# Attention with plain 64-column values, a separate output product, and a combination added up on TensorE

### What does this kernel compute?

```python
# x (128, 64, 128); ctx_1024 (128, 64, 128); fside_BxSx4_0 (128, 64, 4); H = 16, D_K = D_V = 64
def _L0_xattn_ref(queries, keys, values, boxes, Wq, bq, Wk, bk, Wv, bv, Wo, bo, Wg, bg):
    emb = box_relational_embedding(boxes)
    g = jax.nn.relu(jnp.einsum('bnmd,hd->bhnm', emb, Wg) + bg[None, :, None, None])
    q = (queries @ Wq.T + bq).reshape(b, nq, H, D_K).transpose(0, 2, 1, 3)
    k = (keys @ Wk.T + bk).reshape(b, nk, H, D_K).transpose(0, 2, 1, 3)
    v = (values @ Wv.T + bv).reshape(b, nk, H, D_V).transpose(0, 2, 1, 3)
    a = jnp.einsum('bhqd,bhkd->bhqk', q, k) / jnp.sqrt(jnp.float32(D_K))
    mn = jax.nn.softmax(jnp.log(jnp.clip(g, 1e-06, None)) + a, axis=-1)
    out = jnp.einsum('bhqk,bhkd->bqhd', mn, v).reshape(b, nq, H * D_V)
    return out @ Wo.T + bo
...
def _L0_ffn_ref(x, gate_w, bias, up_w, up_b, down_w, down_b, sw_up, sb_up, sw_down, sb_down):
    # 8 experts, each token goes to its best 2 with weights w
    combined = jnp.einsum('teh,te->th', eo * 0.1, w)
    shared = (jax.nn.gelu(xf @ sw_up + sb_up, approximate=False) @ sw_down + sb_down) * 0.1
    out = (shared + combined).reshape(b, s, h)
    return out / (jnp.max(jnp.abs(out), axis=-1, keepdims=True) + 1e-06)
...
x = x + _L0_xattn_ref(_layernorm(x, axis=-1), ctx_1024, ctx_1024, fside_BxSx4_0, ...)
x = x + _L0_ffn_ref(_layernorm(x, axis=-1), ...)
```

### Which lines change?

In attention, Wv and Wo are no longer folded. The values of a tile are mapped to 64 columns a head, in two groups instead of four. A new stage weighs each head's values with its turned probabilities in 64x64 fp32 products (32 a tile) into two ring banks; ScalarE copies these to SBUF (`heads_out`), and one product of eight 128x128 fp32 matmuls with the plain Wo makes the output. On TensorE the weighing comes before the mapping of the values, and the output product after it. In the combination the two adds on VectorE are gone: TensorE adds up the shared result and the two scaled results in PSUM through three fp32 products with the identity, and VectorE reads the sum from PSUM. The weights are laid out for this on the host. Hunks that only declare semaphores are cut.

```diff
...
@@ -121,7 +121,7 @@
     with ExitStack() as c:
         sb = lambda n, s, dt=F32: c.enter_context(nc.sbuf_tensor(n, s, dt))
         kron, ybias, identb = sb("gate_weights_spread", [P, P]), sb("out_bias", [P, P]), sb("identity_bf16", [P, P], BF16)
-        amap, bmap = sb("key_query_weight_parts", [P, 2, H * P], BF16), sb("value_map_parts", [P, 2, H * P], BF16)
+        amap, bmap = sb("key_query_weight_parts", [P, 2, H * P], BF16), sb("value_weight_parts", [P, 2, H * DK], BF16)
         raw = sb("raw_weights", [P, 4, HP, P])
         bvs, bcols, bob = sb("value_bias_spread_sb", [P, HP, P]), sb("bias_cols", [P, 3, HP]), sb("out_bias_rows", [P, P])
         box, bbox = sb("boxes", [P, 4, T]), sb("batch_boxes", [P, 8, S])
@@ -143,7 +143,7 @@
         xs, xT = sb("x_parts", [P, 2, 2, P], BF16), sb("xT_parts", [P, 2, 2, P], BF16)
         gs, fts = sb("gate_sides_tile", [P, 2, 2, 320], BF16), sb("features_turned_sb", [P, 2, 2, P])
         st6, mv, var, rs = sb("bn", [P, 2, 6]), sb("mean_var", [P, 2, 2]), sb("var_eps", [P, 2, 1]), sb("rstd", [P, 2, 1])
-        kp, vp = sb("keys_and_queries", [P, H, P]), sb("mapped_values", [P, 2, HP, P])
+        kp, vp, hv = sb("keys_and_queries", [P, H, P]), sb("values", [P, 2, HP, DK]), sb("heads_turned", [P, HP, P])
         z, mx = sb("logits", [P, 2, H, S]), sb("row_maximum", [P, H])
         total, inv = sb("exp_sums", [P, H]), sb("inverse_sums", [P, 2, H])
         pT = sb("probs_turned_sb", [P, HP, P])
@@ -153,10 +153,9 @@
         ring = [c.enter_context(nc.psum_tensor(f"ring{n}_psum", [P, K4, P], F32)) for n in range(3)]
         out_ps = c.enter_context(nc.psum_tensor("out_psum", [P, 4, P], F32))
         AO, XT, FT = out_ps[:, 0, :], out_ps[:, 1, :].bitcast(BF16).rearrange("p (k n) -> p k n", k=2), out_ps[:, 2:4, :]
-        maps = sg[:, :, :, :].rearrange("p b n m -> p (b n m)")
         yb = ring[2][:, 0, :]
         block = c.enter_context(nc.Block())
-        wv, wo = (raw[:, n, :, :] for n in range(2, 4))
+        wv, wo = raw[:, 2, :, :].rearrange("p j n -> p (j n)"), raw[:, 3, :, :]
         wkq = raw[:, 0:2, :, :].rearrange("p n j m -> p (n j m)")
         biases = bcols[:, 0:2, :].rearrange("p n j -> p (n j)")
 
@@ -287,7 +286,7 @@
             def split_ctx(t, u, i):
                 pool.wait_ge(c_ld[u], 16 * (i + 1))
                 if not early(t, 2):
-                    pool.wait_ge(vc_s, K4 * (t - 1))
+                    pool.wait_ge(vc_s, 2 * (t - 1))
                 hold(pool, w["held_pool"])
                 pool.tensor_copy(cT[:, u, 0, :], ct[:, u, :]).then_inc(ch_s, 1)
                 pool.wait_ge(ch_s, t + 1)
@@ -481,7 +480,7 @@
             dve.wait_ge(folded, 1)
             dve.tensor_tensor(ybias[:, :], yb, bob[:, :], ALU.add).then_inc(ydone, 1)
             dve.wait_ge(high, 2)
-            dve.tensor_tensor(bmap[:, 1, :], maps, bmap[:, 0, :], ALU.subtract).then_inc(low, 1)
+            dve.tensor_tensor(bmap[:, 1, :], wv, bmap[:, 0, :], ALU.subtract).then_inc(low, 1)
             clip(1)
             keys_out(0)
             fractions(1)
@@ -557,13 +556,20 @@
                 for n in range(2):
                     act.wait_ge(pT_s, 2 * t + n + 1)
                     if n == 0 and not early(t, 1):
-                        act.wait_ge(y_s, t)
+                        act.wait_ge(hc_s, t)
                     act.activation(pT[:, n * K4:(n + 1) * K4, :], ring[n][:, :, :], ACT.Copy).then_inc(pe_s, 1)
 
+            def heads_out(t):
+                act.wait_ge(hc_s, t + 1)
+                if not early(t, 1):
+                    act.wait_ge(y_s, t)
+                for n in range(2):
+                    act.activation(hv[:, n * K4:(n + 1) * K4, :], ring[n][:, :, :], ACT.Copy).then_inc(he_s, 1)
+
             def values_out(t):
-                for n in range(K4):
-                    act.wait_ge(vc_s, K4 * t + n + 1)
-                    act.activation(vp[:, n // 2, n % 2 * K4:(n % 2 + 1) * K4, :], ring[n % 3][:, :, :], ACT.Copy).then_inc(ve_s, 1)
+                for b in range(2):
+                    act.wait_ge(vc_s, 2 * t + b + 1)
+                    act.activation(vp[:, b, :, :], ring[2 * (1 - b)][:, :, :].rearrange("p k (n e) -> p (k n) e", e=DK), ACT.Copy).then_inc(ve_s, 1)
 
             act.wait_ge(cen_s, 4)
             act.activation(bturn[:, :, :], bsize[:, :, :], ACT.Ln).then_inc(turn_s, 1)
@@ -581,8 +587,8 @@
             side_high(1)
             waves(0)
             side_high(2)
-            act.wait_ge(folded, 2)
-            act.activation(bmap[:, 0, :], maps, ACT.Copy).then_inc(high, 1)
+            act.wait_ge(vld, 16)
+            act.activation(bmap[:, 0, :], wv, ACT.Copy).then_inc(high, 1)
             side_high(3)
             squares(1)
             logs(1)
@@ -602,10 +608,13 @@
                         waves(i + 1)
                     if exists(i + 2):
                         squares(i + 2)
+                if not first:
+                    heads_out(t - 1)
                 values_out(t)
 
             run_pairs(act, T, body, TAIL)
             probs_out(T - 1)
+            heads_out(T - 1)
 
         @block.tensor
         def _(pe):
@@ -616,12 +625,6 @@
             pe.wait_ge(old, 16)
             for j in range(HP):
                 mm = pe.matmul(yb, bvs[:, j, :], wo[:, j, :], start=(j == 0), stop=(j == HP - 1))
-            mm.then_inc(folded, 1)
-            pe.wait_ge(vld, 16)
-            for j in range(HP):
-                for r in range(2):
-                    n = r * HP + j
-                    mm = pe.matmul(maps[:, n * P:(n + 1) * P], wv[rows(r), j, :], wo[rows(r), j, :], start=True, stop=True)
             mm.then_inc(folded, 1)
 
             def x_turn(t, u):
@@ -658,19 +661,17 @@
                         mm = pe.matmul(out, amap[:, 1, cols], of[:, u, 0, :], start=False, stop=True)
                     mm.then_inc(kc_s, 1)
 
-            def map_values(t, u, last):
-                for n in range(K4):
-                    if n == 3:
-                        pe.wait_ge(ve_s, K4 * t + 1)
-                    elif not last:
-                        pe.wait_ge(ke_s, K4 * (t + 1) + 2 + n)
-                    b, cols = n // 2, slice(n % 2 * BANK, (n % 2 + 1) * BANK)
+            def map_values(t, u, first, last):
+                for b in range(2):
+                    if b == 0 and not last:
+                        pe.wait_ge(ke_s, K4 * (t + 2))
+                    if b == 1 and not first:
+                        pe.wait_ge(he_s, 2 * t - 1)
                     toks = slice(b * S, (b + 1) * S)
                     for k, (cpart, bpart) in enumerate(((0, 0), (0, 1), (1, 0))):
                         for e in range(2):
-                            out = ring[n % 3][e * S:(e + 1) * S, :, :].rearrange("p j n -> p (j n)")
-                            mm = pe.matmul(out, cT[:, u, cpart, toks], bmap[:, bpart, e * HP * P + n % 2 * BANK:e * HP * P + (n % 2 + 1) * BANK],
-                                           start=(k == 0), stop=(k == 2))
+                            out = ring[2 * (1 - b)][e * S:(e + 1) * S, :, :].rearrange("p j n -> p (j n)")
+                            mm = pe.matmul(out, cT[:, u, cpart, toks], bmap[:, bpart, e * BANK:(e + 1) * BANK], start=(k == 0), stop=(k == 2))
                     mm.then_inc(vc_s, 1)
 
             def scores(t):
@@ -705,7 +706,7 @@
 
             def turn_probs(t, u):
                 zf = z[:, u, :, :].rearrange("p h k -> p (h k)")
-                pe.wait_ge(ve_s, K4 * (t + 1))
+                pe.wait_ge(ve_s, 2 * (t + 1))
                 for n in range(2):
                     pe.wait_ge(p_s, 2 * t + 1 + n)
                     for k in range(K4):
@@ -713,17 +714,29 @@
                         mm = pe.transpose(ring[n][:, k, :], zf[:, j * P:(j + 1) * P], w["ident"][:, :])
                     mm.then_inc(pT_s, 1)
 
+            def weigh_values(t, last):
+                pe.wait_ge(pe_s, 2 * (t + 1))
+                if not last:
+                    pe.wait_ge(ke_s, K4 * (t + 2) + 3)
+                hold(pe, w["held_pe"])
+                for quad in range(H // 4):
+                    for b in range(2):
+                        toks = slice(b * S, (b + 1) * S)
+                        for r in range(2):
+                            for o in range(2):
+                                j = quad * 2 + o
+                                mm = pe.matmul(ring[r][rows(o), quad, toks], vp[rows(r), b, j, :], pT[rows(r), j, toks], start=True, stop=True)
+                mm.then_inc(hc_s, 1)
+
             def outputs(t, last):
-                pe.wait_ge(pe_s, 2 * (t + 1))
+                pe.wait_ge(he_s, 2 * (t + 1))
                 if last:
                     pe.wait_ge(x2_s, t)
                 else:
                     pe.wait_ge(xe_s, t + 3)
                     pe.wait_ge(fe_s, t + 3)
-                for j in range(HP):
-                    for b in range(2):
-                        toks = slice(b * S, (b + 1) * S)
```

(55 more changed lines are left out.)

### Where does the old version spend its time?

How to read it: one execution, slowest core, us unless ns; L and a number is a source line. 1 busy time by engine, 2 the same in 40 slices (tenths; PEclk the granted TensorE clock), 3 DMA queues, 4 the chain that set the end, 5 groups by cost and what they waited for, 6 DMA issues and landing times. The chain is left out here.

```text
span 1272.5 us, 50221 instructions
## 1 busy us (share of the span) xinstructions
PE 1045.3 (82%) x18070; PEld 858.7 (67%) x18087; DVE 1015.9 (80%) x1952; ACT 861.9 (68%) x1608; POOL 696.5 (55%) x964
## 2 busy tenths in 40 slices
PE   2389999999999999999999945377697999999400
PEld 2368788878887878787878834255476888888300
DVE  6678898988888888898988745657566888888498
ACT  5467777777777777777777656397595556556273
POOL 3445555555656565655555426756671777777500
PEclk9589999999999999999999975588698999999855
DMA  3411111111111111111111052111222323332174
GB/s 106 159 47 33 35 32 33 32 34 30 34 30 34 30 34 30 34 30 34 30 34 28 16 158 67 47 34 35 74 64 66 87 83 88 85 86 68 55 216 135
DMA packets 96086, 75.91 MB, mean 60 GB/s; under 512 B 15875, under 2 KB 89604, under 8 KB 95636
## 3 DMA queue, kind: packets, MB, share of 16 engines
q1 hardware_dynamic: 87316, 58.18, 16.7%
q0 software_dynamic: 8704, 16.87, 4.3%
HBM read 47.77 MB, written 28.26 MB: 60 GB/s over the span
## 5 line engine op out<-in xcount | busy, mean ns | idle before, releaser
L300 POOL TENSOR_TENSOR logits<-logits,inverse_sums 128x512 f32<-128x512 f32 x128 | 136.2, 1085 | 183.1 <-DVE inverse_sums L516 183.1
L566 ACT ACTIVATE mapped_values<-ring_psum 128x512 f32<-128x512 f32 x256 | 152.8, 597 | 105.7 <-PE ring_psum L672 96.1
L856 POOL DMA_INDIRECT results_dram<-e_y,e_numbers x144 | 169.6, 1178 | 73.5 <-DVE e_y L827 50.0
L672 PE MATMUL ring_psum<-value_map_parts,ctxT_parts 128*64 128x512 bf16 x1536 | 178.4, 382 | 0.0
L1067 POOL DMA_INDIRECT slots_dram<-m_rows,rows_to_fill x128 | 132.3, 1034 | 77.8 <-issue 36.0
L400 DVE TENSOR_TENSOR keys_and_queries<-ring_psum,bias_cols 128x512 f32<-128x512 f32 x256 | 166.6, 684 | 7.6 <-PE ring_psum L658 7.6
L882 ACT ACTIVATE e_hidden<-e_up_psum,up_biases 128x256 f32<-128x256 f32 x288 | 112.8, 474 | 79.2 <-PE e_up_psum L920 69.7
L672 PEld LDWEIGHTS ring_psum<-value_map_parts,ctxT_parts 128*64 128x64 bf16 x1536 | 89.5, 111 | 65.1 <-issue 2.2
L493 DVE TENSOR_REDUCE row_maximum<-scores_and_gates_psum 128x8 f32<-128x512 f32 x128 | 82.5, 686 | 55.2 <-PE scores_and_gates_psum L686 55.2
L726 PE MATMUL out_psum<-mapped_values,probs_turned_sb 128*64 128x128 f32 x2048 | 125.9, 276 | 0.7 <-ACT probs_turned_sb L561 0.7
L726 PEld LDWEIGHTS out_psum<-mapped_values,probs_turned_sb 128*64 128x64 f32 x2048 | 110.5, 137 | 11.8 <-issue 10.8
(11 more groups left out here) (217 smaller groups left out, 3026.3 us busy)
## 6 DMA issues: line engine op xcount, KB each, us to landing
e_rows<-slots_dram SPq DMA_DIRECT2D x72, 129.0 KB, 2.1
c_results<-results_dram SPq DMA_DIRECT2D x16, 512.0 KB, 3.9
gate_sides_tile<-gate_sides_dram SPq DMA_DIRECT2D x256, 18.8 KB, 1.6
x_tile<-in_x SPq DMA_DIRECT2D x64, 64.0 KB, 1.8
ctxT_tile<-in_ctxT SPq DMA_DIRECT2D x64, 64.0 KB, 2.0
key_centres<-key_table_dram SPq DMA_DIRECT2D x64, 64.0 KB, 3.9
x_again<-in_x SPq DMA_DIRECT2D x64, 64.0 KB, 1.8
out<-c_out SPq DMA_DIRECT2D x16, 256.0 KB, 2.4
```

The costliest lines, as they stand in the source:

```text
L300: pool.tensor_tensor(z[:, u, heads, :], z[:, u, heads, :], inv[:, u, heads].unsqueeze(2).to_broadcast([P, HP, S]), ALU.mult).then_inc(p_s, 1)
L566: act.activation(vp[:, n // 2, n % 2 * K4:(n % 2 + 1) * K4, :], ring[n % 3][:, :, :], ACT.Copy).then_inc(ve_s, 1)
L672: mm = pe.matmul(out, cT[:, u, cpart, toks], bmap[:, bpart, e * HP * P + n % 2 * BANK:e * HP * P + (n % 2 + 1) * BANK], start=(k == 0), st ...
L856: pool.indirect_dma_start(results, bass.IndirectOffsetOnAxis(idn[:, q, k:k + 1], 0), y[:, q, k, :], None, bounds_check=2 * T * P - 1, oob_ ...
```

### What were the times without the change?

| | |
|---|---|
| time, median of 3 runs | 1272.78 us (1272.66 to 1273.92) |
| time of the profiled execution | 1274.53 us |
| its span | 1272.5 us |
| TensorE (PE) matmul busy | 1045.3 us (82%) |
| VectorE (DVE) busy | 1015.9 us (80%) |
| ScalarE (ACT) busy | 861.9 us (68%) |
| GpSimd (POOL) busy | 696.5 us (55%) |

### What was expected?

It took TensorE and a nearly as long VectorE/GpSimd chain to bound the attention loop, and VectorE the combination. 1272.8 + 23 (delay) - 2 (set-up) - 13 (combination) gave about 1281 us, range 1259 to 1298.

### What happened to the run time?

Run time went down by 0.71%.

The kernel after took 1264.13 us (median of 4 runs, 1263.92 to 1265.53) against 1273.35 us before on the same chip (4 runs): a ratio of 0.9929, with a 95% interval of 0.9912 to 0.9946. It is 9.2 us faster.

What follows compares the result with a forecast made beforehand.

Steps and rivals of the forecast that it cites:

- attention +21 us: Attention: +23 us over 32 pairs of tiles from the VectorE delay, less 2 us from set-up without folded maps.
- the combination -13 us: Combination: VectorE's 3.7 us a step becomes 2.7 us on TensorE; 16 x 1.0 us less 3 us.
- the delay on VectorE: Attention, even tiles: output's add and 1.12 us clipping follow the scores' start; chain grows 0.75 us a pair, +23 us.
- the slack: Attention loop: VectorE has nothing but work until the inverse sums; if slack absorbs the delay instead, about 1258 us.
- TensorE's work there up to about zero: Attention: values about -1.35 us, 64x64 products 1.16 us, output product unchanged, wait for heads 0.15 us: about zero.
- The values and the weighing together: Attention on TensorE: values about -1.35 us from 2.76 us, weighing 1.16 us, copy-out wait 0.15 us.
- the output product, taken as unchanged: Attention on TensorE: the output product keeps its work, 1.97 us.
- where 2 were foreseen: Set-up of attention: leaving out the folded maps gives back 2 us.
- the loss at the start: Combination's first steps: 3 us taken off the gain, as TensorE's clock is expected to rise only after them.
- The 0.9 us foreseen for a product of 512 columns: Combination on TensorE: from the output product's rate, 1.97 us for 8 full widths of 128 columns; three take 2.7 us.
- The rival of a clock that stays low: Combination: TensorE's clock stays low, time near 1310 us; no separate chance given.
- the prediction's own 5.4 us a step: Combination: three 512-column products on TensorE at the idle clock of 0.5 would take 5.4 us.

### Why was the prediction wrong?

**What happened.** The gain is the combination's: it went from 65.6 us to 49.1 us, and with only that part of the change the kernel took 1256.53 us against 1273.58, 17 us less. The attention part is a loss: alone it took 1280.72 us, 7.1 us more. Together they make -9.2 us (1264.13 against 1273.35). The prediction had the two signs right, but gave attention +21 us and the combination -13 us, and so forecast 1281 us and a slower kernel.

**The step that failed: the delay on VectorE.** The prediction said that the output product, now right before the next scores, would hold up VectorE's add and the clipping behind it, that the next row maximum would start 0.75 us later in every second tile, and that all of this would reach the end: +23 us. The order came as foreseen: add at 414.24, clipping at 414.58, row maximum at 414.94, after scores at 414.01. The size did not. The row maximum starts 0.93 us after the scores in place of 0.76: 0.17 us later. The reason is the clipping, booked at its old duration of 1.12 us. It takes 0.44 us in its new place. And of the 0.17 us nothing reached the end.

**Why the clipping is short.** The 1.12 us were not its own work: the same line shows 0.42 us in the set-up. Before the change the clipping was issued 0.2 us after GpSimd's scaling of the probabilities had begun (412.13 against 411.93), and by these traces waited for the scaling's first half; the wait stands inside its recorded duration, not as idle time. After the change the add of the output holds it back until the scaling is over at 414.50. With the clipping put ahead of the add, so that it began 0.13 us before the scaling, it took 0.43 us and the scaling's two halves 2.21 in place of 2.04 us; with two small reciprocals ahead, so that it came 0.56 us into the scaling, it took 0.77 us and ended 1.33 us after the scaling's start, as it had before the change (1.32 us). In these runs whichever starts first has its own duration, and the other waits. The Trainium skill, page "SBUF — State Buffer", section "Who interferes with whom", states that a VectorE instruction with two SBUF inputs contends with a GpSimd instruction that reads SBUF, and that issue order decides who blocks. Clipping and scaling are such a pair, and the traces agree.

**A second error in the same step: the slack.** The prediction took the chain over VectorE and GpSimd to the next keys for the one that sets the loop, with nothing but work on VectorE. That GpSimd's context parts release TensorE there is so, and a large delay on VectorE is paid. With the clipping done three times the row maximum came 1.02 us later than in the full change, the stretch from the odd tile's scores to the next keys grew from 13.10 to 13.88 us, and the kernel took 1285.87 us, 22 us more.

But a small one is not paid, because VectorE is not alone. In the middle of the stretch its gating also needs ScalarE's exp, and it starts 7.42 us after the scores before and after the change. After it VectorE, though it began 0.17 us later, was ready first and waited 0.15 us for the exp. It had caught up: two operations on the turns, just ahead of the gating, took 0.41 and 0.29 us in place of 0.52 and 0.40, while GpSimd's cast beside them took 0.55 in place of 0.29. With the clipping put ahead of the add the row maximum started 0.76 us after the scores again, the two operations took 0.53 and 0.40 us, the gating started at 7.41, and a pair still took 21.23 us (21.24 in the full change).

Counted from the kernel before, the row maximum of the run with three clippings came 1.19 us later and the stretch grew by 0.78, so 0.41 us were absorbed. By an estimate from these numbers, the predicted delay of 0.75 us would have cost 0.34 us a pair, some 10 us in the 30 pairs whose clipping was tripled, and not 23.

With 0.17 in place of 0.75 the prediction's own sum gives about 1263 us. That this is so near the measured time is luck: the 5 us that it still books for the delay were not paid, the losses below were not in it, and the combination gave 3.5 us more.

**What the loop does lose.** A pair grew by 0.15 us, in the other stretch, from the even tile's keys to the next scores: 8.0 to 8.14 us. The prediction added TensorE's work there up to about zero. Weighing, values and output product now take 414.01 - 409.38 = 4.63 us where output product and values took 413.34 - 408.85 = 4.49. The values and the weighing together came out as foreseen: the values hold TensorE for 1.55 us (410.48 to 412.03) in place of 2.69 (410.65 to 413.34), the wait for ScalarE to copy out the first half of the heads included, and the weighing takes 1.10. With 4 of the 12 value matmuls of each tile left out, 0.43 us of work, a pair became only 0.22 us shorter, so TensorE did wait there. The term that was mis-sized is the output product, taken as unchanged. It holds TensorE for 1.98 us (412.03 to 414.01) after 1.80 us (419.15 to 420.95) for the same columns in pairs of half width; its weight loads show 191 ns against 137. That the loads are the reason wasn't tried. Over the loop the stretch gives +4.2 us.

**The ends of attention.** The last tile's chain is longer, since weighing, copying out and the full output product now follow one another (the output product starts 2.35 us after the weighing): +2.0 us, which the sum left out. The set-up without the folded maps gave back 1.2 us where 2 were foreseen.

**The combination.** The prediction had the mechanism and was 3.5 us short in size. TensorE adds a step in 2.57 us (2.7 foreseen), three products that show as six records, 0.43 us apart at full clock. VectorE had taken 3.81 us in the mean (3.7 foreseen). So a step gives 1.24 us and not 1.0, and the loss at the start was 1.9 us and not 3: from the first scaling to the first maximum 5.1 us in place of 3.2. The 0.9 us foreseen for a product of 512 columns (0.86 measured) follows from the 1.80 us for which the old output product held TensorE, not from the 1.97 us named for it, which would give 0.98. Idle before, TensorE starts with a granted clock of 0.50 (1.2 GHz) and has 1.00 (2.4 GHz) from the stretch at 1220 us on, after being busy from 1215 us: the rise that the forecast counted on. The rival of a clock that stays low did not occur. It would have cost 5.1 us a step by an estimate, six times the 0.86 us between two records at a granted clock of 0.50; the prediction's own 5.4 us a step would have made about 1321 us, not the 1310 it gave.

### What carries over to other kernels?

A duration in a trace is not a property of the instruction: before an operation of VectorE or GpSimd is booked at a new place, look at what the other of the two runs beside it in the old one, and ask what shorter durations the same line shows elsewhere. Here the clipping stood in the same trace with 0.42 us, in the set-up. When a chain is found to set a loop, find its slack as well, by asking at each step what other engine's work ends just as late, since a small delay can vanish in it while a larger one is paid in full. And add up an idle engine's new work at both of its clocks, and forecast which of the two it will get.

### What did the runs show of the hardware?

GpSimd loses in the same way when VectorE is first. In the set-up its pow (L273) took 1.64 us after the change, 0.58 before, in step with VectorE's low parts of the value weights:

```profile
47.87 1.22 DVE L483 TENSOR_TENSOR value_weight_parts<-raw_weights,value_weight_parts 128x1024 bf16<-128x1024 f32 x1
47.89 1.64 POOL L273 TENSOR_TENSOR rstd<-var_eps,minus_half 128x1 f32<-128x1 f32 x1
```

```profile
47.29 2.27 DVE L484 TENSOR_TENSOR value_map_parts<-scores_and_gates_psum,value_map_parts 128x2048 bf16<-128x2048 f32 x1
47.29 0.58 POOL L274 TENSOR_TENSOR rstd<-var_eps,minus_half 128x1 f32<-128x1 f32 x1
```

Before, VectorE's first input came from PSUM, and a 2.27 us operation beside it left GpSimd alone; now both inputs come from SBUF, and GpSimd's operation took 1.06 us more beside an operation of half the size. This was seen in the two traces and not tried by itself.

An fp32 product of 512 columns by the identity shows as two records, 0.43 us apart at full clock and 0.86 us at half: 1.7 ns for each column of the whole product at full clock (0.86/512).
